# The seven last weight pieces of a three-stage transformer kernel, loaded together into the projection weights' freed space

## The diff under test

The seven last pieces no longer go through the staging slots. In step 6, once the last projection M2 has been filled, the projection weights Wqkv are no longer read; SyncE then loads all seven pieces into that space. Their high and low halves are made in steps 7 and 8, the last self-attention unit: high halves 0 to 2 ahead of the exponential of step 7 and 3 behind its probabilities, 4 to 6 in step 8; low halves 0 to 2 in step 8 after GpSimd's p_lo of the last unit, and 3 to 6 after the last oT. The other ten pieces are spread over steps -1 to 5: two each in steps -1, 0 and 5, one each in steps 1 to 4. The feed-forward stage's own piece, Bd, goes into the same space.

```diff
@@ WeightStream.load, high
+        if n in self.apart:
+            sp.dma_start(self.staged(n), self.pieces[n][0]).then_inc(self.apart[n][1], 16)
...
+        if n in self.apart:
+            act.wait_ge(self.apart[n][1], self.apart[n][2])
@@ self_attention
-        pieces = stream.shares(AFTER_CROSS, len(stream.pieces), range(-1, units))
+        late = len(stream.pieces) - LATE_PIECES
+        of_Wqkv = w["Wqkv"][:].rearrange("p l d n -> p (l d n)").bitcast(F32)
+        for n in range(LATE_PIECES):
+            stream.apart[late + n] = of_Wqkv[:, LATE_SIZE * n:LATE_SIZE * (n + 1)], late_in[n // 3], 16 * min(3, LATE_PIECES - n // 3 * 3)
+        pieces = stream.shares(AFTER_CROSS, late, (-1, -1, 0, 0, 1, 2, 3, 4, 5, 5))
@@ sync
+                if t == units - 2:
+                    sp.wait_ge(m_fill, projs.filled(t, 0, "M2"))
+                    for n in range(LATE_PIECES):
+                        stream.load(sp, late + n)
@@ scalar, behind oT
+                if t == units:
+                    for n in range(4, 7):
+                        stream.high(act, late + n)
                 for n in pieces.get(t, ()):
 
                     stream.high(act, n)
+
+                if t == units - 1:
+                    for n in range(3):
+                        stream.high(act, late + n)
@@ scalar, behind the first copies of p4
+                    if t == units - 1:
+                        stream.high(act, late + 3)
@@ vector, ahead of oT
+                if t == units:
+                    dve.wait_ge(p_lo, units)
+                    for n in range(3):
+                        stream.low(dve, late + n)
@@ vector, behind oT
+                if t == units:
+                    for n in range(3, 7):
+                        stream.low(dve, late + n)
...
+LATE_PIECES, LATE_SIZE = 7, 768
@@ feed_forward
+        stream.apart[late_piece] = w["Wqkv"][:].rearrange("p l d n -> p (l d n)").bitcast(F32)[:, LATE_SIZE * LATE_PIECES:], stream.late_in[2], 32
```

More of the change, by code:

```diff
@@ L96, in __init__ @@
         self.first_stage = []
+        self.apart, self.late_in = {}, [ctx.enter_context(nc.semaphore(f"w_late_in{n}")) for n in range(3)]
         self.high_done, self.low_done = (ctx.enter_context(nc.semaphore(n)) for n in ("w_high_done", "w_low_done"))
@@ L114, in staged @@
         rows, *free = src.shape
+        if n in self.apart:
+            flat = self.apart[n][0][0:rows, 0:int(np.prod(free))]
+            return flat.rearrange("p (a b) -> p a b", a=free[0]) if len(free) == 2 else flat
         flat = self.stage[n % self.SLOTS][0:rows, 0:int(np.prod(free))]
@@ L120, in load @@
     def load(self, sp, n):
-        if self.SLOTS <= n < 2 * self.SLOTS:
+        if n in self.apart:
+            sp.dma_start(self.staged(n), self.pieces[n][0]).then_inc(self.apart[n][1], 16)
+        elif self.SLOTS <= n < 2 * self.SLOTS:
             sp.dma_start(self.staged(n), self.pieces[n][0]).then_inc(self.first_loaded[n - self.SLOTS], 16)
@@ L970, in self_attention @@
         bo_added, link_s, link_n, link_r, link_p, link_i = (sem(n) for n in ("bo_added", "link_s", "link_n", "link_r", "link_p", "link_i"))
+        late_in = stream.late_in
         kv_bias_in, bo_in, rot_in, masked = (sem(n) for n in ("kv_bias_in", "bo_in", "rot_in", "masked"))
@@ L1490, in feed_forward @@
         d_f, d_hl = sb("df", [P, NB]), sb("dhl", [P, 2, NB], F16)
+        stored = sem("stored")
         setup, stats, agg, msd, rsd, xd, n_hi, n_lo, x_fill, x_read = (
@@ L1494, in feed_forward @@
             sem(n) for n in ("l_fill", "a_fill", "a_hi", "a_lo", "step", "exp_d", "wide_d", "mask_fill", "mask_read", "share_fill", "share_read", "slot_ready"))
-        g_fill, g_read, u_fill, u_read, h_hi, h_lo, d_done, d_step, d_hi, d_lo, y_fill, y_read, stored = (
-            sem(n) for n in ("g_fill", "g_read", "u_fill", "u_read", "h_hi", "h_lo", "d_done", "d_step", "d_hi", "d_lo", "y_fill", "y_read", "stored"))
+        g_fill, g_read, u_fill, u_read, h_hi, h_lo, d_done, d_step, d_hi, d_lo, y_fill, y_read = (
+            sem(n) for n in ("g_fill", "g_read", "u_fill", "u_read", "h_hi", "h_lo", "d_done", "d_step", "d_hi", "d_lo", "y_fill", "y_read"))
         BdT = sb("BdT", [ERS, 2, HID], F16)
         late_piece = stream.add(io["f_Bd"], BdT[:, 0], BdT[:, 1], WS * SCALING) - 1
+        stream.apart[late_piece] = w["Wqkv"][:].rearrange("p l d n -> p (l d n)").bitcast(F32)[:, LATE_SIZE * LATE_PIECES:], stream.late_in[2], 32
         block = ctx.enter_context(nc.Block())
@@ L1849, in build @@
         with ExitStack() as ctx:
-            feed_forward(nc, io, sb_x, {**common, **f_w}, stream, tiles)
+            feed_forward(nc, io, sb_x, {**common, **f_w, "Wqkv": Wqkv}, stream, tiles)
 CORES = 8
```

## What the kernel has to compute

```python
x = x + xattn(layernorm(x), ctx, mask)          # 16 heads of 128, 257 context rows
x = x + attn(layernorm(x))                      # 32 heads of 64, 8 KV heads, rotary, causal, 32 positions
x = x + ffn(layernorm(x))                       # DFF 704, silu(gate) * up, rank-16 experts
# ffn: gate_base = x @ Wg.T, up_base = x @ Wu.T
#   h = silu(gate_base + x @ Ag_e.T @ Bg_e.T * 2) * (up_base + x @ Au_e.T @ Bu_e.T * 2)
#   out = silu(gate_base) * up_base @ Wd.T + sum over e of (h @ Ad_e.T @ Bd_e.T * 2) * weight_e
```

## The kernel as it stood

| | |
|---|---|
| time, median of 3 runs | 545.06 us (543.82 to 546.7) |
| the profiled execution's own time | 544.75 us |
| its span, slowest core (core 5) | 542.2 us |
| spans of the 8 cores | 535.8 to 542.2 us |
| granted TensorE clock, mean by core | 0.901 to 0.916 |
| VectorE busy from 378 to 394 us | 15.71 of 16 us |
| VectorE busy from 394 to 413 us | 17.49 of 19 us |
| VectorE busy from 413 to 431 us | 17.43 of 18 us |
| VectorE busy from 431 to 449 us | 10.33 of 18 us |
| VectorE busy from 449 to 468 us | 7.78 of 19 us |
| low halves (line 141) of B, two | 3.7 us, mean 1897 ns |
| low halves of Wd, three | 4.9 us, mean 1648 ns |
| low half of Ad, the large piece | 0.8 us, 806 ns |

### Profiler output for the unedited kernel

The page is one execution under the profiler, slowest core; times in us unless marked ns, Lnnn a source line. Parts: engine busy times, 40 slices in busy tenths (PEclk is TensorE's granted clock), DMA queues, the critical chain, the costliest instruction groups (busy, mean ns, idle before and its releaser), DMA issues. The chain is left out here.

```text
span 542.2 us, 8645 instructions; the slowest of 8 cores (535.8 to 542.2 us)
## 1 busy us (share of the span) xinstructions
PE 411.0 (76%) x3070; PEld 250.6 (46%) x3070; DVE 375.6 (69%) x730; ACT 289.3 (53%) x754; POOL 245.6 (45%) x242
## 2 busy tenths in 40 slices
PE   2665889889887998989967546767776575489994
PEld 0223446546655575656646123444444354344542
DVE  4767788977588857877554487977989954375232
ACT  3454477766576576775540144556645655135540
POOL 1191467542583445634230475658645731305540
PEclk9897999999999999999986965988978967689997
DMA  8814112210110030000000431123202210000001
GB/s 243 235 17 122 59 60 61 60 61 20 41 60 22 7 113 19 5 2 10 0 1 0 132 108 32 37 64 83 84 20 60 59 33 0 12 1 0 1 0 39
DMA packets 18970, 26.87 MB, mean 50 GB/s; under 512 B 2800, under 2 KB 13520, under 8 KB 18656
## 3 DMA queue, kind: packets, MB, share of 16 engines
q1 hardware_dynamic: 18928, 26.33, 16.8%
HBM read 24.52 MB, written 1.80 MB: 49 GB/s over the span
## 5 line engine op out<-in xcount | busy, mean ns | idle before, releaser
L780 PE MATMUL proj<-wkv_hl,c_hl 128*128 128x512 f16 x384 | 93.3, 385 | 10.9 <-DVE k_b L566 5.0
L424 ACT ACTIVATE k_sq<-k_b 128x128 f16<-128x128 f32 x128 | 37.9, 298 | 52.3 <-DVE k_b L566 52.3
L780 PEld LDWEIGHTS proj<-wkv_hl,c_hl 128*128 128x128 f16 x384 | 36.1, 99 | 51.0 <-issue 10.4
L393 POOL TENSOR_TENSOR p_f<-p_f,p_scl 128x1028 f32<-128x1028 f32 x16 | 38.6, 2413 | 44.7 <-DVE p_scl L677 44.7
L1316 PE MATMUL a_proj<-a_wqkv,nT 128*128 128x512 f16 x144 | 40.6, 433 | 12.8 <-DVE nT L1269 6.9
L1536 POOL TENSOR_TENSOR m_h<-m_hf,m_h 128x512 f16<-128x512 f32 (+1 forms) x18 | 21.2, 1192 | 34.4 <-ACT m_h L1565 34.3
L494 ACT ACTIVATE p_f<-s_n,s_min 128x257 f32<-128x257 f32 x64 | 31.9, 501 | 7.2 <-DVE s_min L654 7.2
L780 PE MATMUL proj<-wq_hl,nT 128*128 128x512 f16 x96 | 25.7, 423 | 9.9 <-DVE wq_hl L141 5.3
L819 PE MATMUL score<-kT,qT 128*128 128x257 f16 x192 | 27.7, 281 | 6.4 <-DVE s_min L654 5.0
L1063 POOL TENSOR_TENSOR a_s<-a_s,a_pscl 128x512 f32<-128x512 f32 x8 | 9.1, 1141 | 51.7 <-DVE a_pscl L1260 51.7
L362 POOL TENSOR_SCALAR k_ms<-k_ss 128x8 f32<-128x8 f32 x16 | 3.1, 197 | 63.6 <-ACT k_sq L424 63.5
(11 more groups left out here) (237 smaller groups left out, 1076.5 us busy)
## 6 DMA issues: line engine op xcount, KB each, us to landing
c_in<-in_ctx SPq DMA_DIRECT2D x16, 256.0 KB, 2.7
w_stage<-in_a_Wqkv SPq DMA_DIRECT2D x6, 512.0 KB, 4.3
w_stage<-in_Wo SPq DMA_DIRECT2D x4, 512.0 KB, 5.3
w_stage<-in_a_Wo SPq DMA_DIRECT2D x4, 512.0 KB, 6.9
a_v<-v_rows SPq DMA_DIRECT2D x32, 64.0 KB, 2.2
w_stage<-in_Wq SPq DMA_DIRECT2D x3, 512.0 KB, 8.0
biases<-in_bq SPq DMA_DIRECT2D x1, 1024.0 KB, 13.1
biases<-in_a_b SPq DMA_DIRECT2D x1, 1024.0 KB, 6.0
```

The costliest lines, as they stand in the source:

```text
L393: pool.tensor_tensor(p_f[:], p_f[:], p_scl[:].unsqueeze(2).broadcast_to([P, XKV, SE]), ALU.mult).then_inc(p_nd, 1)
L424: act.activation(k_sq[:, c, k * XD:(k + 1) * XD], k_b[:, c, k * XD:(k + 1) * XD], ACT.Square, accum_out=k_ss[:, c * XKV + k:c * XKV + k + ...
L780: ins = pe.matmul(out[0:a.shape[-1], 0:b.shape[-1]], a, b, start=(n == 0), stop=(n == len(terms) - 1))
```

## Forecast, written ahead of the run

The prediction took VectorE to bound the middle self-attention steps. About 4.5 us won in steps 2 to 7, less about 0.2 us at the end, gave -4.3 us, taken as -4.0: 541.0 us, range 537.5 to 544.8.

## Timing with the edit

The kernel now needs 0.62% less time.

The changed kernel takes 541.79 us (median of 9 runs, 539.75 to 543.47) against 545.19 us of the kernel before in the same session: a ratio of 0.9938, 95% interval 0.9913 to 0.9963, or 3.4 us less.

The account below looks back on a forecast made before the run.

Parts of the forecast that it names:

- 4.5 us were counted for steps 2 to 7 of self-attention: Self-attention steps 2 to 7: the gains claimed for the single steps, together about 4.5 us.
- 0.2 for its end: Last exponential of self-attention: three high halves of some 2.5 us against 2.23 us of ScalarE idle, about 0.2 us lost.
- the sum of 4.3: Whole kernel: the summed change of -4.3 us, taken as -4.0 since other cores stand differently.
- VectorE bounds the middle steps: Middle steps of self-attention: VectorE busy nearly throughout, TensorE waiting for the query copies it makes late in each step.
- 0.8 us come back directly in step 5, and more through GpSimd: Step 5: VectorE reaches M2 0.8 us earlier; with GpSimd's second product running alone, the block ends about 1.3 us earlier.
- 1.0 to 1.3 us for steps 4 and 5 each: Steps 4 and 5: one low half less in each, claimed to save 1.0 to 1.3 us per step.
- 0.8 us for step 6: Step 6: claimed to save 0.8 us, though its two low halves are swapped for others of the same size.
- 0.3 us each for steps 2 and 3: Steps 2 and 3: only 0.3 us saved in each, as M2 is filled only as the low halves end.
- 0.8 us for step 7: Step 7: 0.8 us saved, as low halves no longer stretch a GpSimd subtraction on the chain.
- the end has room: End of self-attention: three low halves (2.9 us) fit in VectorE's 5.72 us idle, four (2.2 us) beside 4.82 us of matmuls.

## Afterwards

### Why the prediction came out as it did

The kernel was forecast at 541.0 us and took 541.8; the direction and the total held. The terms of the sum held less well: 4.5 us were counted for steps 2 to 7 of self-attention, less 0.2 for its end, and the steps show 3.2. A step t projects one unit of work, takes the softmax of the one before and sums out the one before that; it is timed from the exponential of the step before to its own, as the mean of 8 cores. That the total came so near is partly luck: some 3.1 us were counted for steps 4 to 6, which won 1.1, and 0.6 for steps 2 and 3, which won 1.3; and the sum of 4.3 had been rounded down to 4.0.

**The main cause.** The low halves of the weights, which VectorE makes, slowed GpSimd, and GpSimd's work set the pace of the steps; the change took them away from it. VectorE's low half reads two operands from SBUF; when it runs beside a GpSimd operation, the one that begins second ends late by about what is left of the other: GpSimd's subtraction of 1.15 us took 1.96 us beside a low half of 0.81 us, and a low half of 0.41 us took 2.32 us beside a GpSimd operation of 2.12 us. Four of the five steps that won (2, 4, 5 and 7) did so by this. With a low half in the form of the removed ones put back, steps 2 to 5 returned to 18.23, 16.12, 18.89 and 18.06 us (before: 18.28, 16.18, 18.83, 18.15; changed: 17.76, 15.43, 18.52, 17.35). With about the same VectorE time put back, but one operand in PSUM, steps 2, 4 and 5 stayed at 17.81, 18.55 and 17.51 us. And in the kernel before, a wait that kept the low halves of step 7 away from GpSimd's subtraction, with no work removed, gave 14.88 us where the change gave 14.87 and the kernel before 15.77. The Trainium skill states this on the page "SBUF — State Buffer", section "SBUF: two separate sides": VectorE with two SBUF inputs and a GpSimd operation that reads SBUF contend for one port pair, whichever starts first holds it for the whole instruction, and the other is blocked, not slowed in proportion. The traces agree in kind: a low half of 0.41 us that began 0.07 us behind a GpSimd operation ended 0.27 us after it, having taken 2.32 us, and PSUM-fed operations left GpSimd's products at 3.14 us where low halves made them 3.78.

**"VectorE bounds the middle steps": half right.** It was busy nearly throughout, but much of that was time in which it was held. In step 5 of the changed kernel it idles 1.17 us for chunk M2, the last part of the projection that it takes out of PSUM, and is then held just as long as before by GpSimd. Only in step 3 was VectorE's own time the limit: it reached M2 3.64 us after its low halves began, with no idle time, and now does so after 3.00 us, and the step is shorter by 0.62 us (core 3). With VectorE time put back from PSUM it reached M2 0.36 us later than in the changed kernel, and the step lost 0.37 us (both on core 3).

**"0.8 us come back directly in step 5, and more through GpSimd", 1.0 to 1.3 us for steps 4 and 5 each: too much.** The two ways do not add up. Reaching M2 earlier gains little while GpSimd's long product holds VectorE until it has ended: with VectorE time put back from PSUM it reached M2 0.56 us later in step 5 on core 1, and the step was 0.15 us longer. What passes on is GpSimd's own gain, 0.66 us in the two products of step 5 (3.80 to 3.14). Step 5 won 0.80 us, step 4 only 0.31. Part of both is TensorE's clock: between cores whose first score matmul took equally long, step 5 won 0.66 us and step 4 0.49. In step 4 on core 3 GpSimd's two products fell from 3.18 to 2.48 us, but VectorE, which is now held at an earlier product, has one of 0.41 us left to do behind the hold; and on six cores that matmul went from 0.39 us to 0.51 or 0.61, on core 3 as the granted clock over the scores went from 1.00 to 0.50.

**"0.8 us for step 6": this is the step that failed outright.** It keeps two low halves, of another matrix but of about the same total width (1408 against 1280), as the prediction itself said. The 0.8 us had no reason in the forecast, and the runs show none. Step 6 on core 5, before and then changed:

```profile
423.72 4.46 DVE L141 SCALAR_TENSOR_TENSOR f_WdT<-w_stage,f_WdT 128x768 f16<-128x768 f32 x2
...
425.65 3.65 POOL L1045 TENSOR_TENSOR a_qks<-a_qk,a_rot_q 128x512 f32<-128x512 f32 x2
...
420.72 4.60 DVE L149 SCALAR_TENSOR_TENSOR f_wgu<-w_stage,f_wgu 128x704 f16<-128x704 f32 x2
...
422.66 3.78 POOL L1063 TENSOR_TENSOR a_qks<-a_qk,a_rot_q 128x512 f32<-128x512 f32 x2
```

GpSimd's products are still stretched, to 3.78 us where they took 3.65, and the step went from 18.07 to 18.21 us. The mean of the cores rose by 0.05 us only, as on three of them (17.95 to 17.97 us) the first score matmul took 0.39 us and not 0.61.

**"0.3 us each for steps 2 and 3": too little.** They won 0.52 and 0.75 us. For step 2 a GpSimd operation had been overlooked, the subtraction in the next layer norm, which fell from 1.20 to 0.66 us. For step 3 the row had been read on core 5, where TensorE ran 12 projection matmuls in 4.45 us (granted clock 0.62) instead of 2.76 (1.00, core 3), so that M2 looked late and VectorE in time. Without core 5 the step won 0.62 us.

**"0.8 us for step 7" and "the end has room": right.** Step 7 won 0.90 us, 0.80 on six of the cores. From the last exponential to the feed-forward stage it took 15.49 us against 15.47, with all seven low halves in it where there had been one of 0.28 us. The 0.2 us counted as lost to three high halves ahead of that exponential were not lost: ScalarE still idled 0.31 us there, where it had idled 2.23.

That 3.2 us in the steps and 3.4 us in the time lie so close shows less than it seems. In the profiled executions the spans of the 8 cores are shorter by 2.7 us in the mean, as the stretches that were not to gain took 0.5 us more, 0.23 of them in the feed-forward stage, where only the place of one weight piece was changed. Such differences between executions are left unexplained.

### What to carry to other kernels

Where VectorE and GpSimd both read SBUF, background work on VectorE can cost what it adds to the GpSimd operations beside it more than its own time, as in four of the five steps that won here; look for operations of one shape whose durations differ (here 0.88 to 2.73 us for one low half) and ask what ran beside them. Such work belongs into stretches where GpSimd rests; in step 7 a one-line wait did as much for the step as the new place (14.88 and 14.87 us, from 15.77). Gains of two bounds on one step are not added: the later one decides, and it should be read on several cores, and compared between cores on which TensorE's matmuls took equally long.

### What was not expected

The feed-forward stage, the same work in every kernel here, took 74.63 to 74.81 us on all eight cores of the kernel before, but up to 77.28 us on single cores of the changed kernel with low halves put back into steps 2 to 5. There the granted TensorE clock stood otherwise at the stage's start. Windows of that kernel with low halves refilled, of equal place from the stage's start on core 0 and then on core 3 (us, busy us of each engine, granted clock, DMA share, GB/s):

```profile
464.00:472.00 8.00, 2.04 (x16) 1.54 (x16) 4.08 (x16) 1.26 (x2) 4.11 (x7) 0.64 0.06 18
472.00:480.00 8.00, 7.28 (x48) 3.38 (x49) 6.43 (x23) 3.09 (x6) 0.00 (x0) 0.72 0.01 2
...
466.70:474.70 8.00, 2.05 (x16) 1.55 (x16) 4.09 (x16) 1.26 (x2) 4.09 (x7) 0.78 0.06 18
474.70:482.70 8.00, 7.29 (x43) 3.17 (x44) 6.43 (x23) 2.12 (x5) 0.00 (x0) 0.58 0.01 2
```

Core 3 had the higher clock (0.78 against 0.64) while TensorE was busy for 2 of 8 us, and the lower (0.58 against 0.72) in the 8 us after, where TensorE was busy for more than 7: it ran 43 matmuls there and core 0 ran 48. It had also had a shorter last step, 14.68 us against 15.87 from the last exponential. So core 3 was 1.19 us shorter in its last step and 2.33 us longer in the next stage (77.28 against 74.95 us); that the one brings the other was not tried. Differences of 1 to 2 us between single runs or single cores of this kernel are of that size, which is why the steps were compared and not the spans.
